# Second phase of a two-layer block: a pair's three gate and up chunks in a row, then transposes, then the whole down product

## The chip, the core and the metric

The kernel runs on one core of one Trainium2 chip. The metric is the device time of one execution in microseconds; three runs of the kernel before gave 119.79, 119.67 and 119.29 us, a median of 119.67 us.

## The reference, cut to what matters

Sixteen sequences of 256 positions by 128 features go through self-attention and then through a gated feed-forward layer; each layer has a layer norm ahead of it and one behind it, and a residual.

```python
x = x + layernorm(attention(layernorm(x), Wq, bq, Wk, bk, Wv, bv))
n = layernorm(x)
gate = n @ (w_gate / 127).T        # 128 -> 384
up   = n @ (w_up / 127).T          # 128 -> 384
h = silu(gate) * up
x = x + layernorm(h @ (w_down / 127).T)   # 384 -> 128
```

## The kernel before, in words

The kernel is written engine by engine: every engine has its own instruction stream in the order in which the code lists it, and the engines meet only at semaphores that they wait for by count. No scheduler moves anything. Phase A does attention, one sequence a step. Phase B does the feed-forward layer, one pair of sequences (m = 0 to 7) a step; a pair has 512 positions, which are the 512 columns of one PSUM bank. Between the phases the functions named `seam` write by hand how the last attention steps mix with pairs 0 and 1.

In phase B the hidden width of 384 is cut into three chunks of 128. For each chunk TensorE makes the gate product in `bank_g` and then the up product in `bank_u` (`gate_up`, line 925): two matmuls of 512 columns each, since the normalised input is held as a high and a low part (`xn2T_hi`, `xn2T_lo`). `bank_g` is two banks in turn (`bank_q`, `bank_v`), and so is `bank_u` (`bank_k`, `bank_s`). ScalarE reads the gate bank (`silu_chunk`, line 479, raises `silu_ready`), VectorE multiplies the result with the up bank (`hidden_chunk`, line 690, raises `hid_ready`). So a bank of one chunk is wanted again two chunks later. The down product of a pair (`down`, line 939) is 24 matmuls of 128 columns into `bank_y` (`bank_p` or `bank_o`), done one step after the pair's chunks.

The input of pair m + 1 is prepared in step m: VectorE normalises (`normalise2` makes `xn2`, two pairs ahead), TensorE transposes it into `bank_t` (`transpose_xn2`, line 915), ScalarE copies the high part out (`xn2T_hi_out`, line 471), VectorE subtracts it to get the low part (`xn2T_lo_out`, line 683, raises `xn2T_ready`), and only then may the chunks of pair m + 1 begin. Behind the down product ScalarE sums squares (`y_mean_squares`), GpSimd raises to the power -1/2 (`rs_y`), VectorE scales and adds (`residual2`), and SyncE stores.

In the seam VectorE and ScalarE still finish attention. `residual1(b)` (VectorE, line 644) waits for GpSimd's power for sequence b, raises `x1_done`, and `deviations(b)` (ScalarE, line 412) needs that; GpSimd's next power in turn waits for the deviations of two or three sequences before. The sequences are numbered to `A_END` = 15.

Of the kernel before, what the change touches and what calls it, by code (L numbers as in the profile page):

```python
# [6 lines left out]
def sandwich_block(nc, x_in, wq_in, bq_in, wk_in, bk_in, wv_in, bv_in, wg_in, wu_in, wd_in, out):  # L7
# [17 lines left out]
    HC = H // P  # L25
    GB = 2
    FK = GB * J
# [13 lines left out]
    with ctx:  # L41
# [85 lines left out]
        bank_g, bank_u = [bank_q, bank_v], [bank_k, bank_s]  # L127
# [248 lines left out]
        def _(act):  # L376
# [94 lines left out]
            def xn2T_hi_out(m, u):  # L471
                if not runs(m, NM):
                    return
                act.wait_ge(xn2T_ps, m + 1)
                if not isinstance(m, int) or m >= 2:
                    act.wait_ge(u_ps, (m - 1) * HC)
                nc.scalar.activation(xn2T[0][:, u], bank_t[:], ACT.Copy).then_inc(xn2T_hi, 1)

            def silu_chunk(m, c, par):
                if not runs(m, NM):  # L480
                    return
                act.wait_ge(g_ps, m * HC + c + 1)
                if not isinstance(m, int) or m * HC + c >= 2:
                    act.wait_ge(hid_ready, m * HC + c - 1)
                nc.scalar.activation(silu_g[:, par], bank_g[par][:], ACT.Silu, scale=W_SCALE * XN2_SCALE).then_inc(silu_ready, 1)  # L485

            def y_mean_squares(m, u):
                if not runs(m, NM):
                    return
                for n, half in enumerate(halves(m)):  # L490
                    act.wait_ge(y_ps, m + n + 1)
                    for k in half:
                        last = nc.scalar.activation(square_y[:, u, k], y_tile(m, u, k), ACT.Square,  # L493
                                                    scale=MS_SCALE, accum_out=ms_y[:, u, k:k + 1])
                    last.then_inc(ms_y_ready, 1)

            def step_b(m, u):
                y_mean_squares(m - 2, u)
                silu_chunk(m, 0, (u * HC + 0) % 2)
                silu_chunk(m, 1, (u * HC + 1) % 2)  # L500
                xn2T_hi_out(m + 1, 1 - u)
                silu_chunk(m, 2, (u * HC + 2) % 2)

            def seam():
                deviations(A_END - 5, 0)
                mean_squares(A_END - 3, 0)
                pT_out(A_END - 2, 1)
                qw_out(A_END, 1)
                xn2T_hi_out(0, 0)
                exponentials(A_END - 1, 0)  # L510
                act.wait_ge(x1_done, A_END - 3 + FREE)
                deviations(A_END - 4, 1)
                mean_squares(A_END - 2, 1)
                pT_out(A_END - 1, 0)
                exponentials(A_END, 1)
                nc.scalar.activation(table_load[:, 1:2], minus_half[:, 0:1], ACT.Silu)
                pT_out(A_END, 1)
                silu_chunk(0, 0, 0)
                xn2T_hi_out(1, 1)
                silu_chunk(0, 1, 1)  # L520
                act.wait_ge(x1_done, A_END - 2 + FREE)
                mean_squares(A_END - 1, 0)
                silu_chunk(0, 2, 0)
                deviations(A_END - 3, 0)

                silu_chunk(1, 0, 1)
                act.wait_ge(x1_done, A_END - 1 + FREE)
                deviations(A_END - 2, 1)
                mean_squares(A_END, 1)
                silu_chunk(1, 1, 0)  # L530
                xn2T_hi_out(2, 0)
                act.wait_ge(x1_done, A_END + FREE)
                deviations(A_END - 1, 0)
                silu_chunk(1, 2, 1)
                act.wait_ge(x1_done, A_END + 1 + FREE)
                deviations(A_END, 1)

# [10 lines left out]
        def _(dve):  # L548
# [134 lines left out]
            def xn2T_lo_out(m, u):  # L683

                if not runs(m, NM):
                    return
                dve.wait_ge(xn2T_hi, m + 1)
                nc.vector.tensor_tensor(xn2T[1][:, u], bank_t[:], xn2T[0][:, u].bitcast(F32), ALU.subtract).then_inc(xn2T_ready, 1)

            def hidden_chunk(m, c, u, par):  # L690

                if not runs(m, NM):
                    return
                if c == 0 and (not isinstance(m, int) or m >= 2):
                    dve.wait_ge(y_ps, m - 1)
                dve.wait_ge(u_ps, m * HC + c + 1)
                dve.wait_ge(silu_ready, m * HC + c + 1)
                nc.vector.scalar_tensor_tensor(hid[:, u, c], silu_g[:, par], W_SCALE * W_SCALE * XN2_SCALE, bank_u[par][:],  # L698
                                               ALU.mult, ALU.mult).then_inc(hid_ready, 1)
# [15 lines left out]
            def step_b(m, u):  # L715
                hidden_chunk(m, 0, u, (u * HC + 0) % 2)
                hidden_chunk(m, 1, u, (u * HC + 1) % 2)
                xn2T_lo_out(m + 1, 1 - u)
                residual2(m - 2, u)
                hidden_chunk(m, 2, u, (u * HC + 2) % 2)  # L720
                normalise2(m + 2, u)

            def prologue():

# [28 lines left out]
            def seam():  # L753
                cv_out(A_END - 1, 0)
                normalise2(0, 0)
                residual1(A_END - 4, 1)
                row_maxima(A_END - 1, 0)
                score_maxima(A_END - 1, 0)
                exponent_bias(A_END - 1, 0)
                xn2T_lo_out(0, 0)  # L760
                cv_out(A_END, 1)
                residual1(A_END - 3, 0)
                row_maxima(A_END, 1)
                score_maxima(A_END, 1)
                exponent_bias(A_END, 1)
                normalise2(1, 1)
                residual1(A_END - 2, 1)
                hidden_chunk(0, 0, 0, 0)
                xn2T_lo_out(1, 1)
                hidden_chunk(0, 1, 0, 1)  # L770
                hidden_chunk(0, 2, 0, 0)
                normalise2(2, 0)

                hidden_chunk(1, 0, 1, 1)
                residual1(A_END - 1, 0)
                hidden_chunk(1, 1, 1, 0)
                xn2T_lo_out(2, 0)
                residual1(A_END, 1)
                hidden_chunk(1, 2, 1, 1)
                normalise2(3, 1)  # L780

            def before(i):
# [12 lines left out]
        def _(pe):  # L795
# [129 lines left out]
            def gate_up(m, c, u, par, exact_hi):  # L925
                if not runs(m, NM):
                    return
                if c == 0:
                    pe.wait_ge(xn2T_ready, m + 1)
                if not isinstance(m, int) or m * HC + c >= 2:  # L930
                    pe.wait_ge(hid_ready, m * HC + c - 1)
                for n_w, (ps, done) in enumerate(((bank_g, g_ps), (bank_u, u_ps))):
                    passes = ((0, 0), (0, 1)) if exact_hi else ((0, 0), (0, 1), (1, 0), (1, 1))
                    for n, (w, x) in enumerate(passes):
                        last = nc.tensor.matmul(ps[par][:], wguT[w][:, n_w, c * P:(c + 1) * P], xn2T[x][:, u],  # L935
                                                start=(n == 0), stop=(n == len(passes) - 1))
                    last.then_inc(done, 1)

            def down(m, u, tiles_of_step):
                if not runs(m, NM):  # L940
                    return
                if 0 in tiles_of_step:
                    pe.wait_ge(hid_ready, (m + 1) * HC)
                    if isinstance(m, int) and m == 1:
                        pe.wait_ge(x1_done, A_END + FREE)
                    pe.wait_ge(y_done, m - 1 + FREE)
                for k in tiles_of_step:
                    for c in range(HC):
                        last = nc.tensor.matmul(y_tile(m, u, k), hid[:, u, c, k * P:(k + 1) * P], wdT[:, c],  # L949
                                                start=(c == 0), stop=(c == HC - 1))  # L950
                if any(tiles_of_step[-1] == half[-1] for half in halves(m)):
                    last.then_inc(y_ps, 1)

            def step_b(m, u, exact_hi):
                gate_up(m, 0, u, (u * HC + 0) % 2, exact_hi)
                gate_up(m, 1, u, (u * HC + 1) % 2, exact_hi)
                transpose_xn2(m + 1, 1 - u)
                down(m - 1, 1 - u, range(0, FK // 2))
                gate_up(m, 2, u, (u * HC + 2) % 2, exact_hi)
                down(m - 1, 1 - u, range(FK // 2, FK))  # L960

            def seam_a():
                scores(A_END - 1, 0)
# [54 lines left out]
```

## Time and profile before

| what | value |
|---|---|
| time, median of three runs | 119.67 us (119.29 to 119.79) |
| span of the profiled execution | 118.0 us, on the one core |
| TensorE: matmuls, weight loads | busy 109.1 us (92%), 98.0 us (83%) |
| VectorE, ScalarE, GpSimd | busy 85.2, 83.9, 52.8 us |
| granted TensorE clock, mean | 0.996 |
| phase B on TensorE | from about 66.8 to 112 us |

The span runs from the first to the last instruction. The profiled execution's time is kept as this span only; the median of the runs is 1.67 us above it. Times inside the span are counted from its start. A matmul that waits for nothing starts before the one ahead has ended, so that starts, not ends, show the pace. The same holds to a smaller degree of ScalarE and VectorE, whose next instruction starts about 0.1 us before the end of the one ahead.

### The profile page before, as it was taken

How to read it: one execution, taken by the hardware profiler on the slowest of the kernel's cores; microseconds unless marked ns; L12 is line 12 of the kernel's file. 1: busy time of each engine (PE TensorE's matmuls, PEld its weight loads, DVE VectorE, ACT ScalarE, POOL GpSimd, SP SyncE). 2: the span in 40 equal slices, each digit the busy share in tenths (PEclk: the TensorE clock that was granted, in tenths of full speed). 3: DMA queues.
4: the chain of work that ended last, by engine and by line, in shares of the span. 5: the costliest groups of instructions: out<-in, count | busy, mean ns of one | idle time of the engine just before them, and what ended most of it. 6: DMA issues, size and time to landing. Idle time of an engine off the chain costs nothing.

```text
span 118.0 us, 2853 instructions
## 1 busy us (share of the span) xinstructions
PE 109.1 (92%) x744; PEld 98.0 (83%) x744; DVE 85.2 (72%) x294; ACT 83.9 (71%) x314; POOL 52.8 (45%) x123
## 2 busy tenths in 40 slices
PE   4799999999999999999999999999999999999900
PEld 4778899999999998988978779898989898989900
DVE  0499988887888898695797689677969696928070
ACT  4234697999999999997989998937373747472620
POOL 4364796366566663453535058943030303030450
PEclk9999999999999999999999999999999999999998
DMA  4699300000000000000000000002020202020232
GB/s 89 170 260 350 109 8 0 0 3 3 0 0 0 0 0 0 6 0 0 3 0 3 6 0 0 0 0 94 0 89 0 89 0 89 3 89 8 89 120 64
DMA packets 6157, 5.14 MB, mean 44 GB/s; under 512 B 768, under 2 KB 6144, under 8 KB 6144
## 3 DMA queue, kind: packets, MB, share of 16 engines
q1 hardware_dynamic: 5856, 4.85, 13.3%
q10 hardware_dynamic: 288, 0.13, 0.4%
q8 instruction: 6, 0.10, 0.4%
q14 instruction: 7, 0.06, 0.1%
HBM read 2.89 MB, written 2.10 MB: 42 GB/s over the span
## 4 chain that ended last, share of the span: by engine, by line
PE 78%; ACT 5%; DVE 5%; POOL 3%; issue 2%; DMA 2%; POOLq 1%; DVEq 0%
PE bank_o L903 10%; PE bank_p L949 9%; PE bank_o L949 7%; PE bank_k L879 6%; PE bank_v L866 6%; PE bank_q L860 5%; PE bank_p L892 5%; PE bank_q L935 5%; PE bank_v L935 5%; PE bank_s L879 4%; PE bank_s L935 4%; PE bank_k L935 4%; PE bank_t L849 3%; PE bank_t L922 3%; DMA x_sb<-in_L_attn_x 2%
## 5 line engine op out<-in xcount | busy, mean ns | idle before, releaser
L344 POOL TENSOR_TENSOR rstd_all<-var_all,minus_half 128x6 f32<-128x6 f32 (+1 forms) x24 | 28.4, 1185 | 6.3 <-ACT square_o L408 4.2
L903 PE MATMUL bank_o<-cv,pT 128*128 128x129 f32 x128 | 17.3, 278 | 0.1
L903 PEld LDWEIGHTS bank_o<-cv,pT 128*128 128x128 f32 x128 | 15.6, 191 | 0.7 <-ACT pT L446 0.3
L358 POOL TENSOR_TENSOR ve_y<-ms_y,eps_col 128x4 f32<-128x4 f32 (+1 forms) x9 | 1.8, 201 | 25.9 <-ACT square_y L493 25.9
L641 DVE TENSOR_TENSOR cv<-bank_v,wcv_bias 128x258 f32<-128x258 f32 x16 | 6.8, 425 | 8.4 <-PE bank_o L903 8.3
L419 ACT ACTIVATE square_x<-x_sb,neg_mean 128x128 f32<-128x128 f32 (+1 forms) x32 | 12.6, 407 | 0.3 <-DVE x_sb L650 0.3
L698 DVE SCALAR_TENSOR_TENSOR hid<-silu_g,bank_k 128x512 f32<-128x512 f32 x12 | 8.2, 685 | 5.9 <-ACT silu_g L485 5.8
L949 PEld LDWEIGHTS bank_p<-wdT,hid 128*128 128x128 f32 x96 | 11.7, 192 | 0.5
L949 PE MATMUL bank_p<-wdT,hid 128*128 128x128 f32 x96 | 12.0, 275 | 0.0
L949 PE MATMUL bank_o<-wdT,hid 128*128 128x128 f32 x96 | 11.9, 275 | 0.0
L949 PEld LDWEIGHTS bank_o<-wdT,hid 128*128 128x128 f32 x96 | 11.5, 192 | 0.3
L698 DVE SCALAR_TENSOR_TENSOR hid<-silu_g,bank_s 128x512 f32<-128x512 f32 x12 | 8.2, 684 | 4.5 <-ACT silu_g L485 4.4
L605 DVE TENSOR_SCALAR xn<-x_sb,mv,rstd_all 128x128 f32<-128x128 f32 (+1 forms) x32 | 10.5, 342 | 1.4 <-POOL rstd_all L344 1.3
L326 POOL TENSOR_TENSOR var_all<-ssq_x,d_eps_col 128x2 f32<-128x2 f32 x16 | 3.2, 200 | 17.5 <-ACT square_x L419 17.5
L866 PEld LDWEIGHTS bank_v<-wcv_bias,xnT 128*128 128x128 f32 x64 | 9.6, 191 | 1.2 <-DVE wcv_bias L736 0.4
L446 ACT ACTIVATE pT<-bank_p 128x512 f32<-128x512 f32 x16 | 9.7, 604 | 1.2 <-PE bank_p L892 1.1
L485 ACT ACTIVATE silu_g<-bank_v 128x512 f32<-128x512 f32 x12 | 7.3, 610 | 4.1 <-PE bank_v L935 4.0
L585 DVE BATCH_NORM_STATS2 st<-x_sb 128x6 f32<-128x128 f32 (+1 forms) x32 | 7.6, 279 | 3.3 <-DMA x_sb<-in_L_attn_x 3.3
L485 ACT ACTIVATE silu_g<-bank_q 128x512 f32<-128x512 f32 x12 | 7.3, 607 | 3.7 <-PE bank_q L935 3.6
L866 PE MATMUL bank_v<-wcv_bias,xnT 128*128 128x129 f32 x64 | 9.8, 276 | 0.0
L892 PE MATMUL bank_p<-ident,probs 128*128 128x128 f32 x64 | 9.7, 273 | 0.2 <-ACT probs L456 0.2
L650 DVE SCALAR_TENSOR_TENSOR x_sb<-bank_o,rstd_all,x_sb 128x128 f32<-128x128 f32 (+1 forms) x32 | 9.4, 336 | 0.3 <-POOL rstd_all L344 0.2
(105 smaller groups left out, 282.5 us busy)
## 6 DMA issues: line engine op xcount, KB each, us to landing
out_x<-y_out SPq DMA_DIRECT2D x7, 256.0 KB, 2.1
x_sb<-in_L_attn_x SPq DMA_DIRECT2D x3, 512.0 KB, 7.0
x_sb<-in_L_attn_x SPq DMA_DIRECT2D x2, 128.0 KB, 2.8
x_sb<-in_L_attn_x SPq DMA_DIRECT2D x1, 256.0 KB, 3.2
out_x<-y_out SPq DMA_DIRECT2D x2, 128.0 KB, 2.7
wg_int<-in_L_ffn_w_gate SPq DMA_DIRECT2D x1, 192.0 KB, 7.8
wu_int<-in_L_ffn_w_up SPq DMA_DIRECT2D x1, 192.0 KB, 7.7
wd_int<-in_L_ffn_w_down SPq DMA_DIRECT2D x1, 192.0 KB, 7.6
```

The costliest lines, as they stand in the source:

```text
L344: nc.gpsimd.tensor_tensor(rstd, var, minus_half[:, 0:var.shape[1]], ALU.pow).then_inc(rstd_ready, 1)
L419: last = nc.scalar.activation(square_x[:, u, j:j + 1], x1_sb[:, t, :], ACT.Square, bias=neg_mean[:, t], accum_out=ssq_x[:, u, j:j + 1])
L446: nc.scalar.activation(pT[:, u], bank_p[:].rearrange("p (t s) -> p t s", t=J), ACT.Copy).then_inc(pT_ready, 1)
L485: nc.scalar.activation(silu_g[:, par], bank_g[par][:], ACT.Silu, scale=W_SCALE * XN2_SCALE).then_inc(silu_ready, 1)
L605: last = nc.vector.tensor_scalar(xn[:, u, j], x_sb[:, bass.ds(b * J + j, 1), :], mv1[:, u, j, 0:1], rstd_all[:, u, LN1, j:j + 1], ALU.subt ...
L698: nc.vector.scalar_tensor_tensor(hid[:, u, c], silu_g[:, par], W_SCALE * W_SCALE * XN2_SCALE, bank_u[par][:], ALU.mult, ALU.mult).then_inc ...
L866: last = nc.tensor.matmul(bank_v[:, j * (D + 1):(j + 1) * (D + 1)], xnT[:, u, j * P:(j + 1) * P], wcv_bias[:, 0], start=True, stop=True)
L879: last = nc.tensor.matmul(bank_scores[u][:, j * S:(j + 1) * S], qwT[:, u, j * P:(j + 1) * P], xnT[:, u], start=True, stop=True)
L892: last = nc.tensor.transpose(bank_p[:, at:at + P], probs[:, u, j, t * P:(t + 1) * P], ident[:])
L903: last = nc.tensor.matmul(bank_o[u][:, j * (D + 1):(j + 1) * (D + 1)], pT[:, u, t, j * P:(j + 1) * P], cv[:, u, t, 1:D + 2], start=(t == 0 ...
L935: last = nc.tensor.matmul(ps[par][:], wguT[w][:, n_w, c * P:(c + 1) * P], xn2T[x][:, u], start=(n == 0), stop=(n == len(passes) - 1))
L949: last = nc.tensor.matmul(y_tile(m, u, k), hid[:, u, c, k * P:(k + 1) * P], wdT[:, c], start=(c == 0), stop=(c == HC - 1))
```

## The change

TensorE's order of a step changes: all three chunks of the pair, then the transposes for the next pair, then the whole down product of the pair before. The wait ahead of a chunk is split: the gate matmuls wait for `silu_ready` (the gate bank has been read), the up matmuls for `hid_ready` (the up bank has been read). ScalarE and VectorE follow: three silu, then the squares of y and the high part; three hidden chunks, then `normalise2`, the low part and `residual2`. In the seam the high and the low part of pair 2 move behind the third chunk of pair 1.

```diff
@@ ScalarE
             def step_b(m, u):
-                y_mean_squares(m - 2, u)
                 silu_chunk(m, 0, (u * HC + 0) % 2)
                 silu_chunk(m, 1, (u * HC + 1) % 2)
+                silu_chunk(m, 2, (u * HC + 2) % 2)
+                y_mean_squares(m - 2, u)
                 xn2T_hi_out(m + 1, 1 - u)
-                silu_chunk(m, 2, (u * HC + 2) % 2)
...
                 silu_chunk(1, 1, 0)
-                xn2T_hi_out(2, 0)
                 act.wait_ge(x1_done, A_END + FREE)
                 deviations(A_END - 1, 0)
                 silu_chunk(1, 2, 1)
+                xn2T_hi_out(2, 0)
@@ VectorE
                 hidden_chunk(m, 1, u, (u * HC + 1) % 2)
+                hidden_chunk(m, 2, u, (u * HC + 2) % 2)
+                normalise2(m + 2, u)
                 xn2T_lo_out(m + 1, 1 - u)
                 residual2(m - 2, u)
-                hidden_chunk(m, 2, u, (u * HC + 2) % 2)
-                normalise2(m + 2, u)
...
                 hidden_chunk(1, 1, 1, 0)
-                xn2T_lo_out(2, 0)
                 residual1(A_END, 1)
                 hidden_chunk(1, 2, 1, 1)
+                xn2T_lo_out(2, 0)
                 normalise2(3, 1)
@@ TensorE
-                if not isinstance(m, int) or m * HC + c >= 2:
-                    pe.wait_ge(hid_ready, m * HC + c - 1)
-                for n_w, (ps, done) in enumerate(((bank_g, g_ps), (bank_u, u_ps))):
+                for n_w, (ps, done, bank_left) in enumerate(((bank_g, g_ps, silu_ready), (bank_u, u_ps, hid_ready))):
+                    if not isinstance(m, int) or m * HC + c >= 2:
+                        pe.wait_ge(bank_left, m * HC + c - 1)
...
             def step_b(m, u, exact_hi):
-                gate_up(m, 0, u, (u * HC + 0) % 2, exact_hi)
-                gate_up(m, 1, u, (u * HC + 1) % 2, exact_hi)
+                for c in range(HC):
+                    gate_up(m, c, u, (u * HC + c) % 2, exact_hi)
                 transpose_xn2(m + 1, 1 - u)
-                down(m - 1, 1 - u, range(0, FK // 2))
-                gate_up(m, 2, u, (u * HC + 2) % 2, exact_hi)
-                down(m - 1, 1 - u, range(FK // 2, FK))
+                down(m - 1, 1 - u, range(0, FK))
```

On VectorE this is the seam at pair 1, where the low part of pair 2 stands; `x_sb<-bank_o` is `residual1`, for sequence 15 here, and `xn` is `xn2`, made by `normalise2(3)`.

```order
 L698 SCALAR_TENSOR_TENSOR hid<-silu_g,bank_k 128x512 [waits silu_ready,u_ps]
-L688 TENSOR_TENSOR xn2T_lo<-bank_t,xn2T_hi 128x512 [waits xn2T_hi]
-L650 SCALAR_TENSOR_TENSOR x_sb<-bank_o,rstd_all,x_sb 128x128 [waits rstd_ready]
-L650 SCALAR_TENSOR_TENSOR x_sb<-bank_o,rstd_all,x_sb 128x128
-L698 SCALAR_TENSOR_TENSOR hid<-silu_g,bank_s 128x512 [waits silu_ready,u_ps]
+L650 SCALAR_TENSOR_TENSOR x_sb<-bank_o,rstd_all,x_sb 128x128 [waits rstd_ready]
+L650 SCALAR_TENSOR_TENSOR x_sb<-bank_o,rstd_all,x_sb 128x128
+L698 SCALAR_TENSOR_TENSOR hid<-silu_g,bank_s 128x512 [waits silu_ready,u_ps]
+L688 TENSOR_TENSOR xn2T_lo<-bank_t,xn2T_hi 128x512 [waits xn2T_hi]
 L679 TENSOR_SCALAR xn<-x_sb,neg_mean,rstd 128x128 [waits xn2T_ps,ln2_ready]
```

The low part of pair 2 now stands behind a residual that waits for GpSimd (`rstd_ready`) and behind the third chunk.

On TensorE this is the end of the seam's step 1 in the kernel before: transposes for pair 2, half of pair 0's down product, the third chunk of pair 1, the other half.

```order
L922 MATMUL bank_t<-ident,xn 128x128 [waits xn2T_ready,xn2_ready]
L922 MATMUL bank_t<-ident,xn 128x128 x3
L949 MATMUL bank_p<-wdT,hid 128x128 [waits y_done,hid_ready]
L949 MATMUL bank_p<-wdT,hid 128x128 x5
L935 MATMUL bank_v<-xn2T_hi,wguT_hi 128x512 [waits hid_ready]
L935 MATMUL bank_v<-xn2T_lo,wguT_hi 128x512
L935 MATMUL bank_s<-xn2T_hi,wguT_hi 128x512
L935 MATMUL bank_s<-xn2T_lo,wguT_hi 128x512
L949 MATMUL bank_p<-wdT,hid 128x128 x6
```

Transposes and half of the down product lie between chunks two and three of the pair there. The same place on TensorE in the changed kernel:

```order
L935 MATMUL bank_v<-xn2T_hi,wguT_hi 128x512 [waits silu_ready]
L935 MATMUL bank_v<-xn2T_lo,wguT_hi 128x512
L935 MATMUL bank_s<-xn2T_hi,wguT_hi 128x512 [waits hid_ready]
L935 MATMUL bank_s<-xn2T_lo,wguT_hi 128x512
L922 MATMUL bank_t<-ident,xn 128x128 [waits xn2T_ready,xn2_ready]
L922 MATMUL bank_t<-ident,xn 128x128 x3
L949 MATMUL bank_p<-wdT,hid 128x128 [waits y_done,hid_ready]
L949 MATMUL bank_p<-wdT,hid 128x128 x11
```

The third chunk has moved ahead of the transposes, a wait stands in its middle, and the down product is one piece.

## Rows read from the trace of the kernel before

**Rows 1.** The page's head and first part: busy us (share of the span) xinstructions.

```profile
span 118.0 us, 2853 instructions
PE 109.1 (92%) x744; PEld 98.0 (83%) x744; DVE 85.2 (72%) x294; ACT 83.9 (71%) x314; POOL 52.8 (45%) x123
```

**Rows 2.** The chain that ended last: start, length, what held it.

```profile
66.06 0.70 DVE hid L698
...
109.39 1.15 ACT square_y L493 x8
```

**Rows 3.** Windows: one step; busy PE, PEld, DVE, ACT, POOL (instructions), clock, DMA.

```profile
79.98:85.89 5.91, 5.91 (x43) 5.32 (x42) 5.11 (x14) 3.31 (x12) 1.21 (x2) 1.00 0.15 47
```

**Rows 4.** Timeline of TensorE in the seam: start, length, instruction.

```profile
65.54 1.14 PE L903 MATMUL bank_o<-cv,pT 128*128 128x129 f32 x8
66.81 0.50 PE L935 MATMUL bank_q<-xn2T_hi,wguT_hi 128*128 128x512 f32 x1
67.14 0.39 PE L935 MATMUL bank_q<-xn2T_lo,wguT_hi 128*128 128x512 f32 x1
...
74.38 0.40 PE L935 MATMUL bank_q<-xn2T_lo,wguT_hi 128*128 128x512 f32 x1
```

**Rows 5.** Timeline of TensorE and its weight loads (PEld) in later steps.

```profile
74.85 0.39 PE L935 MATMUL bank_k<-xn2T_lo,wguT_hi 128*128 128x512 f32 x1
74.85 0.19 PEld L935 LDWEIGHTS bank_v<-xn2T_hi,wguT_hi 128*128 128x128 f32 x1
75.08 0.40 PE L935 MATMUL bank_v<-xn2T_hi,wguT_hi 128*128 128x512 f32 x1
...
76.01 0.60 PE L922 MATMUL bank_t<-ident,xn 128*128 128x128 f32 x4
76.45 1.50 PE L949 MATMUL bank_o<-wdT,hid 128*128 128x128 f32 x12
...
83.94 0.39 PE L935 MATMUL bank_v<-xn2T_lo,wguT_hi 128*128 128x512 f32 x1
...
107.85 1.50 PE L949 MATMUL bank_p<-wdT,hid 128*128 128x128 f32 x12
109.19 2.84 PE L949 MATMUL bank_o<-wdT,hid 128*128 128x128 f32 x24
```

**Rows 6.** Timeline of ScalarE, in the seam and in a later step.

```profile
66.80 0.30 ACT L408 ACTIVATE square_o<-bank_o 128x129 f32<-128x129 f32 x1
...
67.05 0.31 ACT L408 ACTIVATE square_o<-bank_o 128x129 f32<-128x129 f32 x1
...
67.57 0.60 ACT L485 ACTIVATE silu_g<-bank_q 128x512 f32<-128x512 f32 x1
68.07 0.39 ACT L419 ACTIVATE square_x<-x_sb,neg_mean 128x128 f32<-128x128 f32 x1
...
84.37 0.60 ACT L485 ACTIVATE silu_g<-bank_v 128x512 f32<-128x512 f32 x1 [1.21 <-PE bank_v L935]
```

**Rows 7.** Timeline of GpSimd in the seam: the power for residual 15.

```profile
71.39 1.32 POOL L344 TENSOR_TENSOR rstd_all<-var_all,minus_half 128x6 f32<-128x6 f32 x1
```

**Rows 8.** Timeline of VectorE, in the seam and in a later step.

```profile
69.90 0.68 DVE L698 SCALAR_TENSOR_TENSOR hid<-silu_g,bank_s 128x512 f32<-128x512 f32 x1
...
71.91 0.69 DVE L688 TENSOR_TENSOR xn2T_lo<-bank_t,xn2T_hi 128x512 fp32r<-128x512 f32 x1
72.75 0.61 DVE L650 SCALAR_TENSOR_TENSOR x_sb<-bank_o,rstd_all,x_sb 128x128 f32<-128x128 f32 x2
73.27 0.68 DVE L698 SCALAR_TENSOR_TENSOR hid<-silu_g,bank_s 128x512 f32<-128x512 f32 x1
73.86 1.11 DVE L679 TENSOR_SCALAR xn<-x_sb,neg_mean,rstd 128x128 f32<-128x128 f32 x4
...
85.07 0.69 DVE L698 SCALAR_TENSOR_TENSOR hid<-silu_g,bank_s 128x512 f32<-128x512 f32 x1
```

**Rows 9.** The page's sixth part: stores, KB each, us to landing.

```profile
out_x<-y_out SPq DMA_DIRECT2D x7, 256.0 KB, 2.1
```

More of the change, by code:

```diff
@@ L950, in down @@
                                                 start=(c == 0), stop=(c == HC - 1))
-                if any(tiles_of_step[-1] == half[-1] for half in halves(m)):
-                    last.then_inc(y_ps, 1)
+                    if any(k == half[-1] for half in halves(m)):
+                        last.then_inc(y_ps, 1)
             def step_b(m, u, exact_hi):
-                gate_up(m, 0, u, (u * HC + 0) % 2, exact_hi)
-                gate_up(m, 1, u, (u * HC + 1) % 2, exact_hi)
+                for c in range(HC):
+                    gate_up(m, c, u, (u * HC + c) % 2, exact_hi)
                 transpose_xn2(m + 1, 1 - u)
-                down(m - 1, 1 - u, range(0, FK // 2))
-                gate_up(m, 2, u, (u * HC + 2) % 2, exact_hi)
-                down(m - 1, 1 - u, range(FK // 2, FK))
+                down(m - 1, 1 - u, range(0, FK))
             def seam_a():
```

## The prediction

> **What bounds the kernel now.** I read the page's busy times first, then the chain that ended last, then windows step by step, then the timelines of the seam. TensorE is busy for 109.1 of 118.0 us [rows 1]. A window over one whole step of phase B, 79.98 to 85.89, has TensorE busy for all of its 5.91 us at a granted clock of 1.00, and no other engine for more than 5.3 us [rows 3]. So in phase B a step costs what its matmuls cost, and only two kinds of thing can move the end: a changed pace of the matmuls, or a wait of TensorE that goes or comes. The tail behind it starts in the chain with 1.15 us of ScalarE squares at 109.39, when TensorE has pair 6's down product done [rows 2].
>
> The pace: gate and up matmuls follow at 0.23 us (74.85 to 75.08), the four transposes take 0.44 (76.01 to 76.45), and twelve down matmuls 1.34 (107.85 to 109.19) [rows 5]. A step is 12 x 0.232 + 0.44 + 2 x 1.34 = 5.90 us, which fills the 5.91 of the window. Nothing is left between the pieces for the change to save in a steady step.
>
> The seam does have waits. Attention's last eight matmuls start at 65.54, at 1.34 / 12 = 0.11 each they are issued by 66.43, but the third chunk of pair 0 starts only at 66.81, 0.05 behind the end of the first hidden chunk (66.06 + 0.70) [rows 2, 4]. Its second matmul comes 0.33 later and not 0.23 [rows 4]: a start out of a wait costs 0.10 more. I use **0.16 us** (0.05 + 0.10, rounded up) from the end of what is waited for to the effective start of a matmul out of a wait.
>
> **The change part by part.**
>
> *TensorE's order and the merged down product.* No matmul is added or removed. Cost nothing, by the sum above.
>
> *Split waits.* Twenty-two chunks get a second wait. In a steady step, counted from its effective start, chunk c starts at 0.93c. A later chunk shows the lags: its second matmul starts at 83.94, so the first counts from 83.71; silu starts at 84.37 (+0.66, 0.60 long), hidden at 85.07 (+1.36, 0.69 long, so done at +2.05) [rows 5, 6, 8]. Chunk 2's gate wants its bank at 1.86, and silu of chunk 0 is done at 1.26. Chunk 2's up wants its bank at 5 x 0.465 = 2.33; hidden of chunk 0 is done at 2.05, with 0.16 at 2.21. Margin 0.12: no cost, though thin. What hides this is the chunk in between: with one bank instead of two, chunk 1's up at 1.40 would stand until 2.21, 0.81 a chunk.
>
> Here a rule can be weighed. The row: the weight load for the matmul at 75.08 starts at 74.85, while the matmul of 74.85 still runs, though a wait stands ahead of that chunk in the code [rows 5]. The Trainium skill, "TensorE: Matmul & The Clock Gate", section "Step-by-step: what each phase is for", says that TensorE pulls weight loads ahead of matmuls in flight; the trace agrees, with 0.23 from load to matmul, and by this rule too a wait that is already met costs nothing.
>
> *Moved low part, steady steps.* The next step wants `xn2T_ready` at 5.91. Silu of chunk 2 runs 2.52 to 3.12. The squares behind it take 1.15 [rows 2], to 4.27; the high part, taken as long as silu, ends at 4.87. On VectorE hidden 2 runs 3.22 to 3.91; the next operation behind a hidden starts 0.59 after it (73.27 to 73.86), so `normalise2` runs 3.81 to 4.92 (1.11) and the low part 4.92 to 5.61 (0.69) [rows 8]. With 0.16 that is 5.77 against 5.91. Margin 0.14: no cost. `residual2` behind it, four operations at some 0.3 (two take 0.61 [rows 8]), ends at about 6.8, that is 0.9 into the next step, where the first hidden chunk comes at 1.36.
>
> *Moved squares and stores at the end.* The squares of pair 6 are still released by the last down matmul of pair 6, which has the same work of TensorE ahead of it: no change. The scaling of pair 5 moves later. Step 7 starts at 109.19 - 2.79 - 2.68 = 103.72; scaled 6.8 later and with 2.1 us to landing [rows 9], pair 5 is stored at 112.6. Its output buffer is wanted for pair 7, whose down matmuls end at 109.19 + 2.84 = 112.03 [rows 5] with squares and a power still to come for the last half. For the first half it is near, but a power for each of two earlier pieces stands ahead on GpSimd; taken at 0, bound 0.3.
>
> *The seam.* Here is the only term. First a gain: with its gate bank free since silu of chunk 0, pair 0's third chunk can go at 66.45 and its gate product is done at 66.45 + 0.23 + 0.39 = 67.07. ScalarE is in two squares then, which start at 66.80 and 67.05 [rows 6], so it is free at 67.30 and silu moves from 67.57 to 67.30: **0.27 earlier**. Behind it stand `deviations(12)` (68.07 before), GpSimd's powers and VectorE's residuals, and I let all of them move by the same 0.27.
>
> Then the loss. Pair 1's third chunk now comes directly behind its second, and its up half waits for the first hidden chunk of pair 1: 69.90 + 0.68 - 0.27 = 70.31 [rows 8]; with 0.16, 70.47. Then 0.47 of up, 0.44 of transposes and 2.68 of down product: TensorE is ready for pair 2 at 74.06. Before, pair 2 started effectively at 74.38 - 0.23 = 74.15 [rows 4]. So far nothing is lost.
>
> But pair 2's low part is late. It ran at 71.91, ahead of the residual of sequence 15. Now it stands behind that residual, which waits for the power that ended at 71.39 + 1.32 = 72.71 [rows 7], and behind a hidden chunk: residual at 72.75, hidden at 73.27, low part at 73.86, done at 74.55 [rows 8]; less the 0.27, 74.28; with 0.16, **74.44**. Pair 2 starts 74.44 - 74.15 = **0.29 us later**, and nothing downstream gives it back, as every later step is full. Bounds: 74.06 if the low part is not late after all (-0.09), 74.71 if GpSimd's powers do not move up (+0.56).
>
> The sum: 118.0 + 0.29 = 118.3 us of span; with the same 1.67 around it 119.96, so **120.0 us** against the median of 119.67, +0.25%. About 0.5% (0.6 us) is what can be told from no change here.
>
> **The rivals.**
>
> 1. *Slower: the low part is late in every step.* For it: the margin is 0.14, and the chain from silu of chunk 2 over hidden and `normalise2` to the low part is all in series. If VectorE's operations did not overlap and each cost a release of 0.10 more (85.07 behind 84.97 [rows 6, 8]), hidden 2 would end at 3.91, `normalise2` run 4.01 to 5.12, the low part 5.22 to 5.91, and TensorE go at 6.07: 0.16 late in each of the five steps 3 to 7, 0.80, with the seam 1.09: 120.8 us. Against it: 73.27 to 73.86 shows the overlap. It decides when the low part ends later than 5.75 into a step.
> 2. *Slower: a wait inside a chunk always stops the weight load being fetched ahead.* 22 x 0.10 = 2.2 us: 122.2 with the seam. Against it: 74.85 to 75.08 [rows 5], a waited start at full pace.
> 3. *Faster: change-overs between the products cost.* If each step's return from a half down product to a chunk cost the 0.10 of rows 4, seven fewer would save 0.7; with the seam at -0.09, 118.9 us. Against it: the sum of 5.90 in a window of 5.91, which leaves 0.01 a step, and 1.34 for twelve down matmuls that are followed by more of the same.
> 4. *Nothing lost in the seam.* If the residual of 15 comes early enough, the end moves by -0.09: 119.6 us. Against it: the power at 71.39 stands behind another power on GpSimd.
>
> **How the numbers follow.** Forecast 0.68 (its own range 119.7 to 120.3); rival 1 0.15; rival 2 0.03; rival 3 0.07; rival 4 0.07. The range 119.2 to 120.8 holds the forecast, rival 4, and the half of rival 1 that is cheaper than its price; it leaves out rivals 2 and 3 and the rest of rival 1, some 0.18. Faster by over 0.5% (under 119.07): rival 3, 0.07. Slower (over 120.27): rivals 1 and 2 and 0.05 of the forecast where GpSimd does not move and the stores cost, 0.23. Within: 0.70.
>
> **What would show it.** In the trace after: steps 3 to 6 of 5.91 us with TensorE full; no wait for hidden ahead of chunk 2's up in them; the low part done 0.2 to 0.3 us before the step ends; in the seam the third chunk of pair 0 at about 66.5, a wait ahead of pair 1's third up of some 0.5, and a wait of about 0.4 for the low part ahead of pair 2. I am wrong if a steady step is longer or shorter than 5.91, or if GpSimd's powers in the seam move by something else than 0.27.

## The result and the profile after

The changed kernel takes 120.79 us (median of 4 runs, 120.64 to 120.91) against 119.48 us (4 runs); the ratio is **1.0104, with an interval of 1.0068 to 1.0140** (the two medians alone give 1.0110). A later measurement beside 17 runs of the kernel before gave 1.0088 (1.0063 to 1.0113). So it is slower by about 1%, or 1.1 to 1.3 us. Now and then an execution of the kernel before, or of a variant, takes some 1.3 to 2.7 us longer than the others, and the ratios leave such executions out where they could be told apart. The predicted 120.0 us had the sign and about a quarter of the size. The measured time lies outside the forecast's own 119.7 to 120.3, and inside the stated range only by luck: 0.01 us below its upper end, in a part that was kept for a rival that did not happen. The page after answers to [rows 1]; in all rows PE is TensorE, PEld its weight loads, DVE VectorE, ACT ScalarE and POOL GpSimd:

```profile
span 118.7 us, 2851 instructions
PE 110.0 (93%) x744; PEld 98.5 (83%) x744; DVE 86.4 (73%) x294; ACT 83.8 (71%) x314; POOL 52.6 (44%) x123
```

Each of these engines has as many instructions as before, and its busy time differs by 1.2 us at most. The chain that ended last shows two places where TensorE stood, and between them steps without a gap (start, length, what held it):

```profile
73.53 0.69 DVE xn2T_lo L688
74.22 0.14 issue
74.36 0.72 PE bank_q L935 x2
...
77.84 2.68 PE bank_o L949 x24
...
83.76 2.68 PE bank_p L949 x24
...
89.67 2.68 PE bank_o L949 x24
...
106.54 0.60 ACT silu_g L485
107.14 1.04 ACT square_y L493 x8
...
108.52 1.02 POOL rs_y L360
...
109.83 0.87 DVE y_out L710 x3
110.70 0.14 issue
110.83 2.93 PE bank_o L949 x24
```

From down product to down product it is 83.76 - 77.84 = 5.92 and 89.67 - 83.76 = 5.91 us, as before [rows 3]. The waits of TensorE after 66 us (us in total, times, longest) name the two places and a third:

```profile
PE bank_o L949 <- DVE y_out L710: 1.2, 1, 1.2
...
PE bank_s L935 <- DVE hid L698: 0.3, 1, 0.3
...
PE bank_q L935 <- DVE xn2T_lo L688: 0.2, 1, 0.2
```

**The seam.** The timeline of the changed kernel, against [rows 4, 6 to 8]; everything ran 0.09 us earlier from phase A on, as the first hidden chunk shows (65.97 against 66.06). Brackets give the idle time of the engine before an instruction, and what ended it:

```profile
65.97 0.69 DVE L698 SCALAR_TENSOR_TENSOR hid<-silu_g,bank_k 128x512 f32<-128x512 f32 x1 [1.92 <-ACT silu_g L485]
66.34 0.48 PE L935 MATMUL bank_q<-xn2T_hi,wguT_hi 128*128 128x512 f32 x1
...
67.20 0.64 ACT L485 ACTIVATE silu_g<-bank_q 128x512 f32<-128x512 f32 x1
...
69.57 0.68 DVE L698 SCALAR_TENSOR_TENSOR hid<-silu_g,bank_s 128x512 f32<-128x512 f32 x1
...
70.31 0.50 PE L935 MATMUL bank_s<-xn2T_hi,wguT_hi 128*128 128x512 f32 x1 [0.29 <-DVE hid L698]
...
71.05 1.32 POOL L344 TENSOR_TENSOR rstd_all<-var_all,minus_half 128x6 f32<-128x6 f32 x1
...
72.40 0.61 DVE L650 SCALAR_TENSOR_TENSOR x_sb<-bank_o,rstd_all,x_sb 128x128 f32<-128x128 f32 x2 [0.75 <-POOL rstd_all L344]
...
72.93 0.68 DVE L698 SCALAR_TENSOR_TENSOR hid<-silu_g,bank_s 128x512 f32<-128x512 f32 x1
...
73.53 0.68 DVE L688 TENSOR_TENSOR xn2T_lo<-bank_t,xn2T_hi 128x512 fp32r<-128x512 f32 x1
...
74.69 0.39 PE L935 MATMUL bank_q<-xn2T_lo,wguT_hi 128*128 128x512 f32 x1
```

Pair 0's third chunk goes early, its silu moves from 67.57 to 67.20, pair 1's third up half stands until the hidden chunk is done, and the low part of pair 2 comes behind the residual and a hidden chunk. Pair 2 starts effectively at 74.69 - 0.23 = 74.46 instead of 74.15: 0.31 us later, or 0.40 against phase A.

**The end.** Here stands what was not foreseen. The timeline after:

```profile
106.80 2.84 PE L949 MATMUL bank_p<-wdT,hid 128*128 128x128 f32 x24
...
108.52 1.01 POOL L360 TENSOR_TENSOR rs_y<-ve_y,minus_half 128x4 f32<-128x4 f32 x1
109.56 1.13 DVE L710 SCALAR_TENSOR_TENSOR y_out<-bank_o,rs_y,x_sb 128x128 f32<-128x128 f32 x4 [1.64 <-POOL rs_y L360]
...
110.83 2.92 PE L949 MATMUL bank_o<-wdT,hid 128*128 128x128 f32 x24 [1.19 <-DVE y_out L710]
...
115.49 0.61 DVE L710 SCALAR_TENSOR_TENSOR y_out<-bank_o,rs_y,x_sb 128x128 f32<-128x128 f32 x2 [0.73 <-POOL rs_y L360]
```

The first row is pair 6's down product, 24 matmuls that issue for 2.68 us, to 109.48. Pair 7's would follow at once, as it did at 109.19 before [rows 5]. It writes the bank in which pair 5 lies until `residual2` has scaled it, and that scaling runs from 109.56 to 110.69. TensorE stands 1.35 us.

It is not VectorE's own new order that holds the scaling so long: VectorE is idle for 1.64 us ahead of it, until GpSimd's power. The power waits for ScalarE's squares of pair 5, and the change put these behind the third silu: silu at 106.54, squares at 107.14, power at 108.52. In the kernel before the squares came first in the step, at 103.91. Whether the move of the squares alone would make the wait, no run shows; the experiments below move the squares and the scaling together.

The last scaling starts at 115.49; before, it was:

```profile
113.82 0.61 DVE L710 SCALAR_TENSOR_TENSOR y_out<-bank_o,rs_y,x_sb 128x128 f32<-128x128 f32 x2 [0.24 <-POOL rs_y L360]
```

That is 1.67 later, 0.31 from the seam and 1.36 from the end. The span grew by only 0.7 (118.0 to 118.7), since in this execution what follows the last scaling took less: its two last stores landed after 1.9 us and not 2.7.

### The profile page after: what moved, and what is told of

It reads as the page before. It is cut to its first block, busy times and chain, and to the rows that moved or that the text cites. A ratio compares the mean times of both kernels' runs of the same rounds, so it can differ in the third digit from the quotient of the medians.

```text
span 118.7 us, 2851 instructions
## 1 busy us (share of the span) xinstructions
PE 110.0 (93%) x744; PEld 98.5 (83%) x744; DVE 86.4 (73%) x294; ACT 83.8 (71%) x314; POOL 52.6 (44%) x123
## 4 chain that ended last, share of the span: by engine, by line
PE 69%; ACT 8%; DVE 8%; POOL 5%; issue 4%; DMA 2%; POOLq 1%; DVEq 0%; ACTq 0%
PE bank_o L903 10%; PE bank_o L949 9%; PE bank_k L879 5%; PE bank_p L892 5%; PE bank_v L866 5%; PE bank_q L860 5%; PE bank_p L949 5%; PE bank_s L879 4%; PE bank_q L935 4%; PE bank_v L935 4%; PE bank_k L935 4%; PE bank_s L935 3%; PE bank_t L849 3%; POOL rstd_all L344 3%; PE bank_t L922 2%
## 5 line engine op out<-in xcount | busy, mean ns | idle before, releaser
L949 PE MATMUL bank_o<-wdT,hid 128*128 128x128 f32 x96 | 11.4, 276 | 1.2 <-DVE y_out L710 1.2
L949 PEld LDWEIGHTS bank_o<-wdT,hid 128*128 128x128 f32 x96 | 11.0, 192 | 1.3 <-issue 1.3
L949 PE MATMUL bank_p<-wdT,hid 128*128 128x128 f32 x96 | 11.4, 275 | 0.0
L949 PEld LDWEIGHTS bank_p<-wdT,hid 128*128 128x128 f32 x96 | 11.1, 192 | 0.1
```

## The experiments

The theory after the result: the loss is these two waits and nothing else. Ratios are to the kernel before, run on the same chip.

**Pair 7 in a bank of its own.** The edit also gives pair 7's squares and powers buffers of their own; those lines are not shown.

```diff
 def y_tile(m, u, k):
     y_bank = bank_o[1] if k in halves(m)[-1] and len(halves(m)) > 1 else bank_y[u]
+    if isinstance(m, int) and m == NM - 1 and k in halves(m)[0]:
+        y_bank = bank_t
...
-        pe.wait_ge(y_done, m - 1 + FREE)
+        if not (isinstance(m, int) and m == NM - 1):
+            pe.wait_ge(y_done, m - 1 + FREE)
```

> The changed kernel, but pair 7's down product no longer waits for the residual of pair 5: its first half goes to bank_t, which is free by then, and its squares and powers have buffers of their own. Theory (two waits: about 0.4 us of the loss in the seam for pair 2's low part, the rest at the end, where pair 7's down product waits 1.2 us for the scaling of pair 5): TensorE goes on at about 109.6 without a gap, the last scaling moves from 115.5 to about 114.2, and the ratio falls from 1.010 to about 1.003 (1.001 to 1.005). Rival (the wait at the end is given back by the stores, which overlapped at the end of the kernel before and no longer do, so that the loss is elsewhere): the gap goes, the stores overlap again, and the ratio stays at 1.008 to 1.011.

Measured: **1.0022 (1.0003 to 1.0041)**. The profiled execution ran 1.7 us late from phase A on, so only distances in it count:

```profile
108.63 2.84 PE L955 MATMUL bank_p<-wdT,hid 128*128 128x128 f32 x24
...
111.30 1.50 PE L955 MATMUL bank_t<-wdT,hid 128*128 128x128 f32 x12
```

Pair 7's first half follows after 111.30 - 108.63 = 2.67 us, the issue time of 24 matmuls: the gap is gone, and most of the loss with it. The rival's ratio is outside the interval. The stores give back a part at most.

**Pair 2's high and low part at their old place in the seam.**

```diff
                 silu_chunk(1, 1, 0)
+                xn2T_hi_out(2, 0)
                 act.wait_ge(x1_done, A_END + FREE)
                 deviations(A_END - 1, 0)
                 silu_chunk(1, 2, 1)
-                xn2T_hi_out(2, 0)
...
                 hidden_chunk(1, 1, 1, 0)
+                xn2T_lo_out(2, 0)
                 residual1(A_END, 1)
                 hidden_chunk(1, 2, 1, 1)
-                xn2T_lo_out(2, 0)
```

> The changed kernel, but in the seam the high and the low part of pair 2 stand where they stood before, ahead of the third chunk's silu and of the residual of sequence 15. Theory (two waits): the wait of TensorE ahead of pair 2 goes, pair 2 starts at about 74.1 by the span and not at 74.46, the wait at the end stays at about 1.2 us, and the ratio falls from 1.010 to about 1.007 (1.005 to 1.009). Rival (the end alone sets the time, the seam is hidden): ratio stays at 1.010.

Measured: **1.0056 (1.0029 to 1.0083)**. TensorE's timeline has pair 2 at 74.37 - 0.23 = 74.14 as expected, with the wait at the end untouched:

```profile
74.37 0.39 PE L935 MATMUL bank_q<-xn2T_lo,wguT_hi 128*128 128x512 f32 x1
...
110.54 2.92 PE L949 MATMUL bank_o<-wdT,hid 128*128 128x128 f32 x24 [1.20 <-DVE y_out L710]
```

The rival, that the seam is hidden, fails: 1.010 is above the interval. Against the two measurements of the changed kernel this edit takes off 0.3 to 0.5%, the bank of its own 0.7 to 0.8%; the intervals allow no finer split.

**Both edits.**

> The changed kernel with both edits: own bank for pair 7's first half, and pair 2's high and low part at their old place in the seam. Theory (two waits make up the whole loss): ratio 0.999 to 1.001, steps of 5.91 us throughout, pair 2 at 74.1. Rival (something else in the change costs, as the split waits or the merged down product): ratio stays above 1.003.

Measured: **0.9996 (0.9977 to 1.0016)**. Nothing of the loss is left, so the merged down product and the split waits cost nothing that can be told, and gain nothing either. With both waits gone this kernel is level with the one before, not faster. One smaller wait that the prediction bounded at 0.3 us shows in its trace: the scaling of pair 7's first half waits 0.32 us for pair 5's store to free its buffer.

```profile
113.20 0.61 DVE L715 SCALAR_TENSOR_TENSOR y_out<-bank_t,rs_y,x_sb 128x128 f32<-128x128 f32 x2 [0.32 <-DMA out_x<-y_out]
113.72 0.60 DVE L715 SCALAR_TENSOR_TENSOR y_out<-bank_o,rs_y,x_sb 128x128 f32<-128x128 f32 x2
```

The last scaling, at 113.72, is not later than before for it.

**The split waits alone, in the kernel before.**

```diff
-                if not isinstance(m, int) or m * HC + c >= 2:
-                    pe.wait_ge(hid_ready, m * HC + c - 1)
-                for n_w, (ps, done) in enumerate(((bank_g, g_ps), (bank_u, u_ps))):
+                for n_w, (ps, done, bank_left) in enumerate(((bank_g, g_ps, silu_ready), (bank_u, u_ps, hid_ready))):
+                    if not isinstance(m, int) or m * HC + c >= 2:
+                        pe.wait_ge(bank_left, m * HC + c - 1)
```

> The kernel before with the split waits alone: the gate matmuls wait for silu, the up matmuls for the hidden chunk; the order of every engine is that of before. Theory (a met wait costs nothing, and in the seam the gate half may go ahead of the hidden chunk): pair 0's third chunk starts at about 66.45 and not 66.81, pair 1's transposes for pair 2 some 0.27 us earlier, all later steps at 5.91; ratio 0.998 (0.996 to 1.000). Rival (a wait inside a chunk stops the weight load being fetched ahead, 0.10 us for each of 22 chunks): steps of 6.2 us, ratio 1.015 or more.

Measured: **0.9997 (0.9979 to 1.0016)**. The seam moves as expected (the third chunk of pair 0 at 66.71 - 0.23 = 66.48, the transposes of pair 2 at 69.77 instead of 70.05, pair 2 at 74.10 - 0.23 = 73.87 instead of 74.15); in the time 0.28 us cannot be told from nothing. The rival's 2.2 us is excluded.

```profile
66.71 0.40 PE L935 MATMUL bank_q<-xn2T_lo,wguT_hi 128*128 128x512 f32 x1
...
69.77 0.66 PE L922 MATMUL bank_t<-ident,xn 128*128 128x128 f32 x4 [0.15 <-DVE xn L679]
...
74.10 0.40 PE L935 MATMUL bank_q<-xn2T_lo,wguT_hi 128*128 128x512 f32 x1
```

**The late scaling alone, in the kernel before, in step 7.** ScalarE's part of the edit; on VectorE `residual2(m - 2, u)` moves behind `normalise2(m + 2, u)` under the same condition.

```diff
 def step_b(m, u):
+    last_pair = isinstance(m, int) and m == NM - 1
-    y_mean_squares(m - 2, u)
+    if not last_pair:
+        y_mean_squares(m - 2, u)
...
     silu_chunk(m, 2, (u * HC + 2) % 2)
+    if last_pair:
+        y_mean_squares(m - 2, u)
```

> The kernel before, with one part of the change alone and only in step 7: the squares of pair 5 behind the third silu, the scaling of pair 5 behind the third hidden chunk. Theory (pair 7's down product waits for the scaling of pair 5, whose bank it writes): in this order the third silu of step 7 ends at 108.2, squares to 109.1, the power to 110.5, scaling to 111.7, so pair 7's down product goes at 111.7 instead of 109.2, twice the wait of the changed kernel (1.2 us); ratio 1.014 to 1.021. Rival (the late scaling costs only through its store, or is given back by stores that no longer overlap): ratio at most 1.008.

Measured: **1.0214 (1.0158 to 1.0271)**. Pair 7's down product goes at 111.79, where the sum had put it at 111.7:

```profile
110.51 1.13 DVE L714 SCALAR_TENSOR_TENSOR y_out<-bank_o,rs_y,x_sb 128x128 f32<-128x128 f32 x4 [1.64 <-POOL rs_y L360]
...
111.79 4.54 PE L957 MATMUL bank_o<-wdT,hid 128*128 128x128 f32 x24 [2.53 <-DVE y_out L714]
```

The same cause in the other kernel, with the wait doubled, gives more than double the loss, and the figure holds a second effect: the 24 matmuls behind the wait take 4.54 us here and not 2.84, of which more below. The execution of the trace took 122.81 us; two of the six took 121.75 and 121.81 at a higher mean clock. By these two the loss is about 1.9 us against the 119.88 of the kernel before, or 1.6%, twice the 0.7 to 0.8% that the own bank took off.

**The seam's part alone, in the kernel before.** The edit is that of the second experiment, turned round.

> The kernel before, with the seam's part of the change alone: the high and the low part of pair 2 behind the third chunk of pair 1. Theory: the low part ends at 74.55 as worked out without any move of the powers on GpSimd, TensorE starts pair 2 at 74.7 to 74.8 instead of 74.15; ratio 1.004 to 1.006. Rival (GpSimd or VectorE make room): ratio below 1.002.

Measured: 1.0144 (1.0090 to 1.0199), above both expectations, three times near 120.7 us and three near 122.0. The trace, of an execution of 120.66 us, has what was expected: the wait for the low part, and pair 2 at 74.92 - 0.23 = 74.69, 0.54 later by the span and 0.63 against its own phase A:

```profile
74.59 0.49 PE L935 MATMUL bank_q<-xn2T_hi,wguT_hi 128*128 128x512 f32 x1 [0.38 <-DVE xn2T_lo L688]
...
74.92 0.40 PE L935 MATMUL bank_q<-xn2T_lo,wguT_hi 128*128 128x512 f32 x1
```

Since the trace and the ratio disagreed, it was run again:

> The kernel before with the seam's part of the change alone, a second time: the six times of its first run fell into two groups, 120.7 and 122.0 us, so that its ratio of 1.014 says little, while its trace shows pair 2 only 0.6 us later and every step behind it as long as before. Theory (0.6 us and no more): ratio 1.004 to 1.008. Rival (the late low part costs something besides that the trace of one execution does not show): ratio 1.012 or more again.

Measured: **1.0020 (0.9988 to 1.0053)**, with the same wait of 0.37 us in the trace. That is below the 1.004 to 1.008 of the theory, though the interval reaches into it, and it excludes the rival. The first figure rests on six scattered times, and by the three near 120.7 alone it would be 1.007; this one rests on ten. Why three ran at 122.0 no trace shows. The two together do not settle what the seam alone costs in time; that it delays pair 2 by 0.6 us in this kernel is in both traces. Beside it the changed kernel was measured again:

> The changed kernel itself, beside the next run on one chip, so that the parts and the whole are compared under like conditions. Theory (two waits): ratio 1.008 to 1.012, the wait ahead of pair 2 and the wait of pair 7's down product in the trace as before.

Measured: **1.0088 (1.0063 to 1.0113)**, and the waits of 1.2, 0.3 and 0.2 us are there again.

**The scaling of pair 5 early again, in the changed kernel.** In step 7 alone ScalarE takes the squares first and VectorE scales behind the second hidden chunk: the edit of the experiment on the late scaling, turned round.

> The changed kernel, but in step 7 ScalarE takes the squares of pair 5 first, and VectorE scales pair 5 behind the second hidden chunk, as in the kernel before; banks and waits as in the changed kernel. Theory: no wait of pair 7's down product any more; but the squares push the first silu of step 7 back by 0.4 us, and the up half of chunk 2, which now has only one chunk between, waits some 0.3 us for its bank; ratio 1.003 to 1.006. Rival (the wait at the end has another cause than the scaling of pair 5): ratio stays at 1.010.

Measured: **1.0075 (1.0048 to 1.0103)**. Pair 7's down product waits no more, but the squares now push the first silu of the step back, and chunk 2's up half stands for its bank:

```profile
106.13 0.50 PE L943 MATMUL bank_v<-xn2T_hi,wguT_hi 128*128 128x512 f32 x1
...
106.96 0.51 PE L943 MATMUL bank_s<-xn2T_hi,wguT_hi 128*128 128x512 f32 x1
...
107.53 2.84 PE L957 MATMUL bank_p<-wdT,hid 128*128 128x128 f32 x24
110.21 2.84 PE L957 MATMUL bank_o<-wdT,hid 128*128 128x128 f32 x24
```

From gate to up it is 106.96 - 106.13 = 0.83 instead of 0.47, a wait of 0.36 where 0.3 was expected. The gate half of that chunk stood too, for its silu: from the start of the step at 104.48 - 0.23 = 104.25 to 107.53 it is 3.28 and not 2.79, so 0.49 is lost in all. 110.21 - 107.53 = 2.68, no gap. This order pays with one wait for the other, so its ratio does not come down to that of the own bank. The ratio is above the expected 1.003 to 1.006, and its interval reaches the rival's 1.010, so it is the trace that rules the rival out: with the scaling early the wait is gone.

**The same with the seam's old order.**

> As the run before, and with the high and low part of pair 2 at their old place in the seam. Theory: ratio 1.000 to 1.003, the rest being the wait of chunk 2 in step 7. Rival: 1.005 or more.

Measured: **1.0038 (1.0007 to 1.0070)**, between the two expectations, with the interval reaching the 1.003 of the theory and not excluding the rival. The trace has the wait of chunk 2 in step 7 left, and 0.49 us is 0.4%, which fits.

## Why the prediction came out as it did, point by point

- *Bound and pace.* Right. TensorE is full in every step and a step takes 5.91 to 5.92 us; no engine became the bound.
- *Merged down product: nothing.* Right, with both waits away the ratio is 0.9996. The change-over rival falls.
- *Split waits: nothing in a steady step, margin 0.12.* Right in the time. The margin was in fact used up for the weight load: in step 2 the load for chunk 2's up comes 0.33 us after the load before it and not 0.23 (0.28 to 0.33 in steps 3 to 6), and the matmul still starts on time (76.55 to 76.78). It is fetched while the matmul of 76.55 runs, as the rule of the Trainium skill has it that was weighed in the prediction ("TensorE: Matmul & The Clock Gate", "Step-by-step: what each phase is for"):

```profile
76.31 0.19 PEld L935 LDWEIGHTS bank_q<-xn2T_lo,wguT_hi 128*128 128x128 f32 x1
...
76.55 0.39 PE L935 MATMUL bank_q<-xn2T_lo,wguT_hi 128*128 128x512 f32 x1
76.64 0.19 PEld L935 LDWEIGHTS bank_k<-xn2T_hi,wguT_hi 128*128 128x128 f32 x1
...
76.78 0.40 PE L935 MATMUL bank_k<-xn2T_hi,wguT_hi 128*128 128x512 f32 x1
```

- *Low part in steady steps: in time.* Right. In step 2 it runs 79.31 to 80.00, and the next step starts at 80.36: 0.36 early, where 5.61 against 5.91 had been worked out. The rival of a late low part in every step did not happen.
- *Seam: 0.29.* The chain came as foreseen: silu 0.28 earlier against phase A (0.27 foreseen), the low part done at 74.21 (74.28). The size was 0.31 by the span and 0.40 against phase A, because the start out of the wait took 0.25 from the low part's end (74.21 to 74.46) and not 0.16. The 0.16 came from one chunk start, which followed a hidden chunk by 0.05. Pair 2 started 0.15 behind the low part (74.21 to 74.36), and pair 7's down product 0.14 behind the scaling (110.69 to 110.83). Why starts out of a wait differ so is not shown.
- *Moved squares and stores at the end: 0, bound 0.3.* **This step failed.** It asked of the late scaling of pair 5 only when its store would land. The other thing that the scaling frees is the bank of y, for which `down` waits at line 946. The text on steady steps had the end of the scaling right, about 6.8 us after the step's start (110.69 - 104.01 = 6.68 measured), though by another path: it summed VectorE's operations, while in the trace each scaling waits for GpSimd's power, 0.18 to 0.30 us in steps 2 to 6 and 1.64 in step 7. The text found this end harmless because the next use it looked at was a hidden chunk. For a steady step the down product's wait is harmless too, since three chunks and the transposes stand ahead of it. In step 8 there are no chunks: pair 7's down product stands directly behind pair 6's, 5.47 into step 7, and the scaling ends 1.2 us later. With 1.3 added at the last scaling the sum would have been 1.6, of which about 1.1 shows in the time.

The forecast of no change that can be measured was therefore wrong. That the time came out slower, as forecast, and inside the range was luck for the larger part: it was owed to a wait that no part or rival of the prediction named.

## What to carry to other kernels

When an order inside a loop is relaxed, a wait that is covered in the steady loop must be looked up again in the steps behind the loop: there the work that covered it is missing, and everything that the moved instruction releases (a bank, a buffer, a store) has to be listed, not the first use alone. What feeds the moved instruction has to be looked up as well: here the late squares on ScalarE held the scaling on VectorE. A late read of a bank does no harm when the next product has another bank to write; here one free bank for the last pair, with buffers for its squares and powers, took away the end's loss without any reordering. And where TensorE already has no gap between products, joining two pieces of one product gains nothing.

## What the runs showed of the hardware that was not expected

**In the one trace with a wait of 2.5 us TensorE's clock fell behind it; behind waits of 1.2 us it did not.** Windows of the kernel before with the late scaling, around its wait (stretch; length; busy time of five engines; granted clock; DMA):

```profile
103.00:109.00 6.00, 6.00 (x43) 5.46 (x42) 2.47 (x4) 2.71 (x11) 0.00 (x0) 1.00 0.13 45
109.00:111.70 2.70, 0.26 (x3) 0.06 (x1) 1.13 (x4) 1.26 (x10) 2.31 (x4) 1.00 0.00 0
111.70:112.20 0.50, 0.41 (x4) 0.45 (x5) 0.37 (x2) 0.00 (x0) 0.10 (x1) 1.00 0.00 0
...
113.20:114.20 1.00, 1.00 (x6) 1.00 (x6) 0.00 (x0) 0.00 (x0) 0.00 (x0) 0.50 0.67 216
...
115.30:116.40 1.10, 1.03 (x7) 0.84 (x6) 0.42 (x2) 0.03 (x1) 0.64 (x1) 0.82 0.05 13
```

After standing for 2.5 us TensorE began its 24 matmuls at the granted clock of 1.00 (2.4 GHz), then fell to 0.50 (1.2 GHz), which every window from 112.7 to 115.3 shows, and rose again at the end. The matmuls took 4.54 - 2.84 = 1.70 us more. It need not be so in each execution: the two of 121.8 us had a mean clock of 0.99 over the span, the three of 122.8 to 123.0 us 0.97 to 0.98; no trace of the two was kept. In the changed kernel the clock stays at 1.00 through the wait of 1.2 us, as it does in its second trace and in that with the seam's old order:

```profile
110.80:113.80 3.00, 2.92 (x24) 2.75 (x24) 1.13 (x4) 0.66 (x6) 1.78 (x4) 1.00 0.29 93
```

**The end gives back a part of a late TensorE.** From the start of the last scaling to the end of the span it is 4.2 us before (113.82 to 118.0), 4.4 with both edits (113.72 to 118.1), but 3.2 in the changed kernel (115.49 to 118.7) and 2.8 with the late scaling in the kernel before (118.08 to 120.9). All twelve traces go by the distance between the last two scalings, of the two halves of pair 7: it is 4.1 to 4.6 us where they start 0.5 or 0.8 us apart, 3.2 to 3.8 where 1.3 apart, and 2.8 where 2.1 apart. So the end of the changed kernel gave back a part of the 1.67 us; how much varies by up to 0.6 us between traces with the same distance. That the stores overlap less is the likely reason; it was not tried by itself and stays open.
